# Expert outputs scattered to their token's place, all W1 splits in the front, and the edge sum in one operation

### What does this kernel compute?

```python
gray = einsum('bchw,c->bhw', x, (0.2989, 0.587, 0.114))
h = abs(conv(gray, scharr)).sum(axis=1) / 2              # two 3x3 filters, 'SAME'
xh = layernorm(h); q, k, v = (xh @ W.T + b for W, b in ...)   # per head of 16 rows
h = h + softmax(q @ k.T) @ v
y = layernorm(h)
val, idx = top_k(softmax(y @ Wg.T), 2); val = val / (val.sum() + 1e-9)
for e in range(8):
    a, b = split(y @ W1[e].T + b1[e], 2)                 # 256 -> 2 * 512
    out += ((a * sigmoid(b)) @ Wo.T + bo) * weight_of(e) # 512 -> 256; zero where e isn't chosen
h = h + out
```

### What does the change do?

Five things are changed. The rows in `rows_in` get two words more, the expert chosen first and twice the token's number, so that a tile's rows say where their results go: GpSimd scatters each tile's gated rows to `by_token`, and SyncE loads them from there contiguously. All sixteen chunks of W1 are split within the front, two a step in the first six steps and one in the next four; the chunk is loaded into the place of `w1_lo` and split there. The edge's absolute values and their sum are one reduction on VectorE that reads PSUM. The residual is loaded in four transfers by SyncE instead of sixteen by GpSimd. The padding rows come from a constant array, and the zeroing of `rows_gated` is gone.

```diff
+SPLIT_AT = [(0, 1), (2, 3), (4, 5), (6, 7), (8, 9), (10, 11), (12,), (13,), (14,), (15,), ()]
...
         def load_chunk(c):
-            if c == 2:
-                sp.wait_ge(S["qkv_split"], 3)
-            if c >= NS:
-                sp.wait_ge(S["w1_lo_made"], c - NS + 1)
-            sp.dma_start(stage[:, c % NS, :], w1_chunk(c)).then_inc(stage_in[c % NS], 16)
+            if c >= NW:
+                sp.wait_ge(S["w1_hi_made"], c - NW + 1)
+            sp.dma_start(w1_raw(c), w1_chunk(c)).then_inc(w1_in[c % NW], 16)
...
-            r = (LEAST_TILES + n) * P
-            sp.dma_start(rows_gated[r:r + P, :], zeros).then_inc(S["regions_zeroed"], 16)
...
-        def store_rows(j, p):
-            r = sp.value_load(tab_out[0:1, ds(j, 1)], min_val=0, max_val=(2 * MAX_TILES - 1) * P)
-            sp.wait_ge(S["e_out_made"], j + 1)
-            sp.dma_start(rows_gated[ds(r, P), :], e_out[:, p, :]).then_inc(e_stored[p], 16)
...
+        for p in range(2):
+            sp.wait_ge(e_stored[p], counts[p])
+        pairs_of = by_token[0:TOP * TILES * P, :].rearrange("(t p k) h -> t k p h", p=P, k=TOP)
+        for t in range(TILES):
+            for k, rows in enumerate((top1, top2)):
+                if t >= NB:
+                    sp.wait_ge(c_loaded[k][t % NB], 16 * (t // NB))
+                sp.dma_start(rows[:, t * H:(t + 1) * H], pairs_of[t, k]).then_inc(c_loaded[k][t % NB], 16)
         def store_results(q):
...
-            act.activation(edge[:, t], ps_conv[t][:, :].rearrange("p (k w) -> p k w", k=2), ACT.Abs).then_inc(S["edge_made"], 1)
...
-            if s < EARLY:
-                split_high(s, stage[:, s % NS, :], stage_in[s % NS], 16 * (s // NS + 1))
+            for c in SPLIT_AT[s]:
+                split_high(c)
...
         def scatter(u):
+            pool.wait_ge(S["xn2_made"], u + 1)
+            pool.tensor_copy(xn2[:, u % 2, :, D + 1], cst[:, C_TOKEN + 2 * u:C_TOKEN + 2 * u + 2]).then_inc(S["pool_step"], 1)
...
-            if s < EARLY:
-                split_low(s, stage[:, s % NS, :])
-        for c in range(EARLY, CHUNKS):
...
-            split_low(c, staged)
...
-                pool.indirect_dma_start(
-                    rows[:, t * H:(t + 1) * H], None, rows_gated[0:MAX_TILES * P, :],
-                    bass.IndirectOffsetOnAxis(ap=gated_i[:, t, k:k + 1], axis=0)).then_inc(c_loaded[k][t % NB], 16)
+            for c in SPLIT_AT[s]:
+                split_low(c)
+
+        for j in range(MAX_TILES):
+            pool.wait_ge(S["e_row_made"], j + 1)
+            pool.wait_ge(S["e_out_made"], j + 1)
+            pool.indirect_dma_start(
+                by_token, bass.IndirectOffsetOnAxis(ap=e_row[:, j:j + 1], axis=0),
+                e_out[:, j % 2, :], None).then_inc(e_stored[j % 2], 16)
...
         def edge_sum(u, t):
-            dve.wait_ge(S["edge_made"], 2 * u + t + 1)
+            dve.wait_ge(S["conv_done"], 2 * u + t + 1)
...
-            dve.tensor_tensor(h_all[:, u % 4, t], edge[:, t, 0], edge[:, t, 1], ALU.add).then_inc(S["h_made"], 1)
+            dve.tensor_reduce(h_all[:, u % 4, t], ps_conv[t][:, :].rearrange("p (k w) -> p w k", k=2), AX.X, ALU.add,
+                              apply_absolute_value=True).then_inc(S["h_made"], 1)
...
         def e_low(j, p):
             dve.wait_ge(S["e_hi"], j + 1)
+            at = ds(j, 1)
+            dve.scalar_tensor_tensor(e_row[:, at], e_in[:, p, D:D + 1], tile_e[:, at], e_in[:, p, D + 1:D + 2],
+                                     ALU.not_equal, ALU.add).then_inc(S["e_row_made"], 1)
             dve.tensor_tensor(xT_e[:, p, 1], ps_et[p][:, 0:KD * P].rearrange("p (k n) -> p k n", k=KD),
```

More of the change, by code:

```diff
@@ L41 @@
 REGION = IMAGES * SIZE + P
+ROW = D + 2
 MAX_TILES = (IMAGES * SIZE * TOP + EXPERTS * (P - 1)) // P
@@ L69, in shape_constants, with pad_rows, build, _build @@
     c[:, C_TILE:C_TILE + MAX_TILES] = np.arange(MAX_TILES)
+    c[:, C_TOKEN:C_TOKEN + TILES] = TOP * (np.arange(TILES) * P + r[:, None])
     return c
-def build(nc, x, scharr, wqT, wkT, wvT, bq, bk, bv, wgT, w1T, b1, woT, bo, consts, zeros, out):
+PADS = EXPERTS + MAX_TILES - LEAST_TILES
+def pad_rows():
+    import numpy as np
+    rows = np.zeros((PADS * P, ROW), np.float32)
+    rows[:, D] = -1.0
+    rows[:, D + 1] = TOP * (TILES * P + np.arange(PADS * P))
+    return rows
+def build(nc, x, scharr, wqT, wkT, wvT, bq, bk, bv, wgT, w1T, b1, woT, bo, consts, pads, out):
     ctx = ExitStack()
     with ctx:
-        _build(nc, ctx, x, scharr, wqT, wkT, wvT, bq, bk, bv, wgT, w1T, b1, woT, bo, consts, zeros, out)
-def _build(nc, ctx, x, scharr, wqT, wkT, wvT, bq, bk, bv, wgT, w1T, b1, woT, bo, consts, zeros, out):
+        _build(nc, ctx, x, scharr, wqT, wkT, wvT, bq, bk, bv, wgT, w1T, b1, woT, bo, consts, pads, out)
+def _build(nc, ctx, x, scharr, wqT, wkT, wvT, bq, bk, bv, wgT, w1T, b1, woT, bo, consts, pads, out):
     ds = bass.ds
@@ L83, in sb, with overlaid @@
         return ctx.enter_context(nc.sbuf_tensor(name, shape, dt))
[L85 to L92, removed]
+    def overlaid(words, *groups):
+        found = []
+        for group in groups:
+            with ExitStack() as held:
+                found += [held.enter_context(nc.sbuf_tensor(name, [P, n], dt)) for name, n, dt in group]
+        sb(f"{groups[0][0][0]}_room", [P, words])
+        return found
     def sem(name):
         return ctx.enter_context(nc.semaphore(name))
-    rows_in = nc.dram_tensor("rows_in", (ROWS, D), F32, kind="Internal").ap()
-    rows_gated = nc.dram_tensor("rows_gated", (2 * MAX_TILES * P, H), F32, kind="Internal").ap()
+    rows_in = nc.dram_tensor("rows_in", (ROWS, ROW), F32, kind="Internal").ap()
+    by_token = nc.dram_tensor("by_token", (TOP * (TILES + PADS) * P, H), F32, kind="Internal").ap()
     resid = nc.dram_tensor("resid", (TILES * P, D), F32, kind="Internal").ap()
@@ L109, in _build @@
     NB = 4
-    w1_hi, res_in, top1 = overlaid(("w1_hi", EXPERTS * WE, F32R), ("res_in", TILES * D, F32), ("top1", TILES * H, F32))
-    w1_lo, top2, result_all, weighed_all = overlaid(
-        ("w1_lo", EXPERTS * WE, F32R), ("top2", TILES * H, F32), ("result", NB * D, F32), ("weighed", NB * H, F32))
+    w1_hi, res_in, top1 = overlaid(
+        EXPERTS * WE, [("w1_hi", EXPERTS * WE, F32R)], [("res_in", TILES * D, F32), ("top1", TILES * H, F32)])
+    w1_lo, w1_raw_all, top2, result_all, weighed_all = overlaid(
+        EXPERTS * WE, [("w1_lo", EXPERTS * WE, F32R)], [("w1_raw", EXPERTS * WE, F32)],
+        [("top2", TILES * H, F32), ("result", NB * D, F32), ("weighed", NB * H, F32)])
     RES_EXPERTS = -(-TILES * D // WE)
@@ new lines, in _build @@
+    wqkv = [wqk[:, 0], wqk[:, 1], wv]
+    gray_hi = gray_all[:, 0:2 * GW].rearrange("p (t c) -> p t c", t=2)
+    gray_lo = gray_all[:, 2 * GW:4 * GW].rearrange("p (t c) -> p t c", t=2)
+    halo_in = halo_all[0:9, 0:2 * SIZE].rearrange("p (t c) -> p t c", t=2)
+    halo_w = halo_all[0:9, 2 * SIZE:2 * SIZE + 4 * P].rearrange("p (t k o) -> p t k o", t=2, k=2)
+    work = sb("work", [P, 5896])
+    h_all = work[:, 0:2048].rearrange("p (b t w) -> p b t w", b=4, t=2)
+    xn2 = work[:, 2048:2048 + 4 * ROW].rearrange("p (b t w) -> p b t w", b=2, t=2)
@@ L150, in _build @@
+    xn2T = work[:, 3080:3592].rearrange("p (k n) -> p k n", k=KD)
+    qT = work[:, 3592:4104].rearrange("p (k n) -> p k n", k=KD)
+    kT = work[:, 4104:4616].rearrange("p (k n) -> p k n", k=KD)
+    v_sb = work[:, 4616:5128].rearrange("p (t w) -> p t w", t=2)
+    masked = work[:, 5128:5384].rearrange("p (t w) -> p t w", t=2)
+    probs = work[:, 5384:5640].rearrange("p (t w) -> p t w", t=2)
+    probsT = work[:, 5640:5896].rearrange("p (t w) -> p t w", t=2)
     band_raw = work[:, 2048:2048 + 6 * P].rearrange("p (q o) -> p q o", q=6)
-    late = (work[:, 4608:4608 + 2 * H], late_1[:, :])
@@ L161, in _build @@
+    wo_raw = work[:, 4616:4616 + KH * D].rearrange("p (k e) -> p k e", k=KH)
+    e_b = work[:, 0:2 * H].rearrange("p (b h) -> p b h", b=2)
+    e_sig = work[:, 1024:1024 + 2 * H].rearrange("p (b h) -> p b h", b=2)
+    e_in = work[:, 2048:2048 + 2 * ROW].rearrange("p (b d) -> p b d", b=2)
+    e_a = work[:, 2564:2564 + 2 * H].rearrange("p (b h) -> p b h", b=2)
+    e_out = work[:, 3588:3588 + 2 * H].rearrange("p (b h) -> p b h", b=2)
     xT = sb("xT", [P, 2 * KD * SIZE], F32R)
@@ L250, in _build @@
     x_in = [sem(f"x_in{i}") for i in range(2)]
-    late_in = [sem(f"late_in{i}") for i in range(2)]
     halo_moved = [sem(f"halo_moved{i}") for i in range(2)]
-    stage_in = [sem(f"stage_in{i}") for i in range(NS)]
+    w1_in = [sem(f"w1_in{i}") for i in range(NW)]
     scattered = [sem(f"scattered{i}") for i in range(2)]
@@ L276, in w1_chunk, with w1_raw @@
         return w1T[(c % KD) * P:(c % KD + 1) * P, c // KD, :]
-    zero_rows = zeros[0:P * D // H, :].rearrange("a (b d) -> (a b) d", d=D)
+    def w1_raw(c):
+        return w1_raw_all[:, c * 2 * H:(c + 1) * 2 * H]
     def zero_behind(queue, e):
```

(132 more changed lines are left out.)

118 lines of the change are left out of this document (34 added, 84 removed).

### What does the profiler show before the change?

The page is one execution under the profiler, slowest core; times in us unless marked ns, Lnnn a source line. Parts: engine busy times, 40 slices in busy tenths (PEclk is TensorE's granted clock), DMA queues, the critical chain, the costliest instruction groups (busy, mean ns, idle before and its releaser), DMA issues.

```text
span 353.9 us, 6983 instructions
## 1 busy us (share of the span) xinstructions
PE 287.5 (81%) x1667; PEld 245.3 (69%) x1668; DVE 263.7 (75%) x713; ACT 122.9 (35%) x257; POOL 136.4 (39%) x149
## 2 busy tenths in 40 slices
PE   0378999999899894943059789999999999768896
PEld 0267988979789893932047557788888888568775
DVE  4914567898999967568928998787878788866764
ACT  1421454534526432222032223223333334354542
POOL 0003304155555455464748967200000000677760
PEclk9995999999999998575559999999999999989999
DMA  7464064154642230569946746833353333588782
GB/s 215 125 208 139 16 193 135 64 169 169 203 135 92 63 120 30 161 231 296 346 130 178 208 172 201 299 112 135 130 194 130 136 131 121 169 279 258 244 263 94
DMA packets 34260, 59.24 MB, mean 167 GB/s; under 512 B 5071, under 2 KB 22239, under 8 KB 33887
## 3 DMA queue, kind: packets, MB, share of 16 engines
q1 hardware_dynamic: 26640, 39.18, 33.4%
q0 software_dynamic: 6016, 18.88, 17.6%
q10 hardware_dynamic: 1583, 0.94, 1.0%
HBM read 40.22 MB, written 22.41 MB: 177 GB/s over the span
## 4 chain that ended last, share of the span: by engine, by line
PE 50%; DVE 17%; issue 11%; DMA 9%; POOL 9%; ACT 1%; SPq 1%; DVEq 0%; ACTq 0%; POOLq 0%
PE bank L1288 29%; PE bank L1149 7%; POOL top L704 5%; PE bank L1161 2%; DMA rows_in<-work,place_i 2%; DVE stats L788 2%; DMA top<-rows_gated,gated_i 2%; PE bank L1273 2%; PE bank L1154 2%; POOL rows_in L642 2%; PE bank L1320 2%; POOL rstd L632 2%; DVE work L929 1%; DVE work L801 1%; PE bank L1204 1%
## 5 line engine op out<-in xcount | busy, mean ns | idle before, releaser
L1288 PE MATMUL bank<-w_hi,xT 128*128 x312 | 107.2, 408 | 4.8 <-DVE xT L1062 4.8
L1288 PEld LDWEIGHTS bank<-w_hi,xT 128*128 128x128 f32 x312 | 59.6, 191 | 18.7 <-issue 7.1
L1288 PE MATMUL bank<-w_lo,xT 128*128 x156 | 61.8, 396 | 0.0
L1149 PE MATMUL bank<-w_lo,front_w 128*128 128x256 f32 x288 | 47.9, 317 | 15.0 <-DVE w_lo L762 15.0
L564 ACT ACTIVATE work<-work 128x512 f32<-128x512 f32 x39 | 24.6, 632 | 84.7 <-DVE work L1070 84.7
L1149 PEld LDWEIGHTS bank<-w_lo,front_w 128*128 128x128 f32 x288 | 41.4, 215 | 17.3 <-issue 13.4
L642 POOL DMA_INDIRECT rows_in<-work,place_i x32 | 32.5, 1016 | 32.3 <-DVE place_i L901 25.0
L1077 DVE TENSOR_TENSOR work<-work 128x512 f32<-128x512 f32 x39 | 36.4, 934 | 3.9 <-ACT work L564 1.0
L1072 DVE TENSOR_TENSOR work<-bank,shared 128x512 f32<-128x512 f32 x39 | 26.9, 689 | 11.5 <-PE bank L1288 10.6
L704 POOL DMA_INDIRECT top<-rows_gated,gated_i x32 | 31.3, 978 | 9.6 <-issue 9.1
L1288 PEld LDWEIGHTS bank<-w_lo,xT 128*128 128x128 f32 x156 | 30.0, 192 | 5.2
(11 more groups left out here) (158 smaller groups left out, 516.2 us busy)
## 6 DMA issues: line engine op xcount, KB each, us to landing
rows_gated<-work SPq DMA_DIRECT2D x39, 256.0 KB, 2.0
shared<-x SPq DMA_DIRECT2D x8, 768.0 KB, 6.4
work<-rows_in SPq DMA_DIRECT2D x38, 128.0 KB, 2.0
shared<-w1T SPq DMA_DIRECT2D x8, 512.0 KB, 3.8
shared<-b SPq DMA_DIRECT2D x8, 512.0 KB, 6.1
resid<-work SPq DMA_DIRECT2D x8, 256.0 KB, 2.4
work<-w1T POOLq DMA_DIRECT2D x4, 512.0 KB, 4.4
late<-w1T POOLq DMA_DIRECT2D x4, 512.0 KB, 4.5
```

Source lines behind the costliest of these rows:

```text
L1149: pe.matmul(dst, band[:, g, 3 * k + dx, :], (gray_hi, gray_lo)[f][:, t, dx:dx + SIZE], start=(n == 0), stop=False)
L1288: last = pe.matmul(ps[:, :], xT_e[:, p, g, k, :], (w1_hi, w1_lo)[f][:, ds(off + k * 2 * H + col, H)], start=(n == 0), stop=(n == 3 * KD - 1))
```

### How fast was the old version?

| What | us |
| --- | --- |
| median of 3 runs | 356.65 |
| the profiled execution, its span | 353.9 |
| busy PE / DVE / ACT / POOL | 287.5 / 263.7 / 122.9 / 136.4 |
| a full front step, between two starts of the attention sum on DVE (81.61 and 96.99 us) | 15.38 |
| start of the first and of the last full product of the expert stage on the chain of waits | 182.22 and 295.83 |
| first gather of the combine stage on the chain | 302.75 |
| traffic and DMA share from 320 to 340 us | 255 GB/s, 0.85 |

### What happened to the run time?

New time over old: 1.0658, so slower.

The changed kernel takes 380.45 us (median of 4 runs, 380.15 to 381.11) against 357.25 us (355.91 to 358.02) before: a ratio of 1.0658 with a 95% interval of 1.0621 to 1.0694. It is 23.2 us slower where 4 to 6 us faster was forecast, and lies far above the range of 342 to 361 us. The profiled execution spans 378.1 us, 24.2 us more than the 353.9 us before.

The account below looks back on a forecast made before the run. Bounds: VectorE and TensorE (about 94% busy) in the front, a 2.975 us tile period for the experts, GpSimd's gathers in the combine stage. 6 + 3 - 7 - 2 - 4 = -4 us, a little more: 351 us, between 342 and 361 us.

Parts of the forecast that it names:

- second split: Front, first six steps: a second 2.38 us GpSimd split may hold back the normalisation in five; half counted, 6 us lost.
- expert stage: Expert tiles: with no splits left beside them, the multiplication on VectorE shortens; 7 us gained.
- combine stage: Last stage: contiguous loads remove the pace of GpSimd's 32 gathers, though the fifth result waits for a buffer; 4 us gained.
- bound of 12 us: Front: the most that the second splits' stalls of the normalisation were to cost, 2.38 us in each of five steps.
- edge sum: Front: the reduction on VectorE takes 0.68 us for 0.42 us, sixteen times, less some waiting; about 3 us lost.
- hand-over: Between front and expert stage: the traffic of W1 and the zeros is gone; 2 us gained.
- worst case of 362 us: Second split stalls VectorE in full, late stores eat the combine gain: 15 - 7 - 2; slower by over 0.5% had 0.24.

### Why was the prediction wrong?

The main cause is the second GpSimd split that each of the first six front steps got. With its subtraction cut to two columns the changed kernel took 366.12 us instead of 380.45 us; with a second subtraction put into the kernel before, and nothing else, that kernel took 369.41 us instead of about 356.5 us. So this part alone costs 13 to 14 us. The second cause is the order on SyncE's queue: with the output stores issued by ScalarE the changed kernel took 371.55 us, 8.9 us less. The two gains add up to 23.2 us, the size of the whole loss; they were not run together, and that the sum comes out is in part a balance. With the six second splits left out the experts still start 11.4 us later than before, which the expert stage (5.9 us shorter) and a combine stage freed of the late stores (3.5 us shorter than before) nearly make up for.

- **The second split was to cost 6 us, half of five stalls of 2.38 us, since part would hide behind TensorE.** This is the step that failed. The mechanism was the right one and was seen: a stall of about 2.1 us of the pair of normalisations. But half of it did not hide. TensorE needs just these rows, it stood still for 3.17 us instead of 0.94 us in a full step, and behind the gap it ran at the lower of its two levels (1.2 instead of 2.4 GHz) for a while: the granted clock of three full steps fell from 1.00 to between 0.83 and 0.91, and one filter took 1.92 us instead of 1.05 us. The steps grew from 15.3 us to between 18.9 and 20.2 us. With the second subtraction put into the kernel before and nothing else, the first expert product came 12.75 us later. One stalled step of that kernel ran at full clock and grew by 1.65 us, as much as TensorE's gap; two at a clock of 0.91 and 0.83 grew by 3.2 and 4.2 us, so there the lower clock took a further 1.5 and 2.5 us. The forecast, with its bound of 12 us, had no term for the clock. (VectorE was busy for 14.2 of the 15.38 us of a full step before, 92% and not 94%; that changes nothing here.)
- **The edge sum was to cost 3 us.** The reduction took 0.68 us, as estimated, but put into the kernel before alone it changed nothing: 356.81 us against 356.48 us. The pass on ScalarE that it replaces stood in the same chain.
- **The hand-over was to gain 2 us.** From the last image's V product on the chain (148.62 us before, 164.73 us after) to the first expert product it lost 6.5 us; in the trace the split of the last chunk holds a conversion of the places for 2.79 us instead of 0.17 us, ahead of the last scatter and the padding rows, and the landing of the scatter before it took 6.05 us where the chain before had 2.83 us. That landing ran beside 2 MB of the experts' bias b1, which SyncE issued at 166.41 us, 1.7 us behind the start of that V product; before, they were issued at 146.30 us, 2.3 us ahead of it. The kernel without the six second splits still starts its experts 11.4 us later than the kernel before: 6.4 us of it are here, and 5.0 us ahead of the V product, where full steps took 16.7 to 16.9 us, two of them at a clock of 0.90. For those 5.0 us the forecast had no term. This rest was read from the traces and not tried by itself.
- **The expert stage was to gain 7 us.** It gained 5.9 us. The multiplication takes 0.69 us from the first tiles on, and the first tile's slow start stayed: 5.04 us for its products. A tile now takes 3.01 us instead of 2.975 us.
- **The combine stage was to gain 4 us.** It lost 7.5 us. That the stores would come late was foreseen, but not its price: the wait was 8.8 us in one piece. With the stores issued by ScalarE the time from the multiplication of the last full tile to the end was 50.9 us, 3.5 us less than the 54.4 us before, so without the late stores the gain would have been about as forecast. The loads ran at 388 and 398 GB/s in two slices of the page, where the gathers had 255 GB/s, but they started late, since the last full tile's scatter landed after 6.75 us, beside 2 MB of residual that SyncE now loads at 315 us, where a plain store took 2.03 us before. Whether the residual is the reason was not tried.

The range failed for the same reason as the sum: the worst case of 362 us took the front at 15 us and the combine stage at no gain, less 2 us for the hand-over, while the runs show 22.6 us for front and hand-over together and a loss in the combine stage.

A move of the second split to a place where only operations with three operands and reads of PSUM follow did not help (380.58 us): there the stall fell on the gray sum, 2.75 us instead of 0.69 us, and the scatters behind the split came later, with 2.2 us of waiting in each of three steps. So the eight splits that the change brought forward were cheaper where they had been. The expert stage that had them beside its tiles was 5.9 us longer; in the front steps, where VectorE and TensorE wait for each other, six of them cost 13 to 14 us.

### What carries over to other kernels?

Work on an engine that looks half idle is not free: look at which of its operations stop another engine, and count each as time of that engine, in the stage where it is to go. If that stage is a chain in which two engines wait for each other, take the whole stall and ask for the clock behind it, not the half of it. When loads and stores share one in-order queue, a store behind a batch of loads waits for the batch; give outputs a queue of their own, and look at the end of the kernel when choosing it: issued by ScalarE the stores gave 8.9 us back here, issued by GpSimd 3.1 us.

### What did the runs show of the hardware?

- Beside a GpSimd subtraction of 128x1024, these operations of VectorE, which read and write SBUF alone, took about the subtraction's rest longer: a 128x2 TENSOR_SCALAR 2.05 us, two 128x256 of them 2.84 us instead of 0.72 us, a TENSOR_TENSOR of 128x512 2.3 to 2.7 us instead of 0.69 us, a SCALAR_TENSOR_TENSOR 2.75 us instead of 0.69 us, a CAST of 128x4 2.79 us instead of 0.17 us. Not every such operation did: a TENSOR_REDUCE of 128x16 and a RECIPROCAL of 128x2 took 0.17 us each at 173.54 and 173.74 us in the changed kernel, inside the subtraction of 172.88 to 175.23 us. A TENSOR_TENSOR of 128x512 with one operand in PSUM took 0.69 us beside it (at 187.29 us in the kernel before), no longer than alone. The Trainium skill, "SBUF — State Buffer", section "Who interferes with whom", says that a VectorE instruction with two SBUF inputs contends with a GpSimd instruction that reads SBUF, and that some single-input ones can contend too, in which case the one that issues later blocks in full. The traces agree, down to the gray sum, a SCALAR_TENSOR_TENSOR with two SBUF inputs, which had been expected to stay free.
- TensorE's granted clock was 1.00 through the full steps of the kernel before, with idle gaps of 0.94 us, and 0.83 to 0.91 in three steps of the changed kernel with gaps of about 3.1 us. The length of the gap alone does not decide it: with the second subtraction alone a step with a gap of 2.58 us ran at 1.00 (the gap ends at 120.31 us), and with the second splits left out a step with a gap of 1.08 us ran at 0.90 (it ends at 125.48 us).
- Sixteen output stores on GpSimd's queue left 8.2 us between the last result and the end, on SyncE's queue 2.4 us, on ScalarE's 2.2 us. The last store on GpSimd's queue landed 2.0 us after its issue; why the end came later still was not tried.
